# Second layer's message stage reordered at both ends, W4 by chunk, last dense product by weight halves, and routed one-hots made sooner, in a four-layer graph network kernel

## The chip, the cores and the metric

The kernel runs on one core of one Trainium2 chip. The metric is the device time of one execution in microseconds (us), lower is better. A core has five engines with queues of their own that run in order: PE (matrix products), DVE (VectorE), ACT (ScalarE), POOL (GpSimd) and SP (SyncE, which here issues DMAs). They meet only at semaphores.

## What is computed

384 nodes of 512 features and 6144 edges pass through four pairs of a graph layer and a feed-forward layer, each added to `x`. All is fp32. The change touches the first feed-forward layer (eight experts, two for each node), the second graph layer, the third feed-forward layer (again eight experts, with a capacity) and the feed-forward part of the fourth graph layer. The second graph layer is

```python
def mish(x): return x * jnp.tanh(jax.nn.softplus(x))
edge_feat = jnp.concatenate([x[src], x[dst], edge_attr], axis=-1)
h = mish(edge_feat @ W1 + b1)
messages = mish(h @ W2 + b2)
agg = jax.ops.segment_sum(messages, dst, num_segments=x.shape[0])
u = mish(jnp.concatenate([x, agg], axis=-1) @ W3 + b3)
y = x + u @ W4 + b4                    # then a layer norm
```

The feed-forward part of the fourth graph layer is `gelu(x1 @ W_ffn1 + b) @ W_ffn2 + b`, with 1024 hidden features.

## The kernel before

One program writes out every engine's queue by hand; the order of the code is the order of each queue. There is no scheduler. Three stages matter.

**Routed experts (first and third feed-forward layer).** A router gives each node two experts. To gather the nodes of each expert, PE multiplies the node rows with one-hot matrices. The rows come in a high part (ACT, `gather_nodes` L833) and a low part, what the high one leaves of fp32 (DVE, L1314); the one-hots (DVE, L1309, tile `tabs`) come in groups of 512 columns, four in the first layer and two in the third. On DVE `places` (L1297 to L1301) works out each node's place, and ends with a copy of the coefficients that PE has turned (`coefT`, L1301). In the first layer PE then adds the experts' biases (L2060), DVE adds them to `x` (L1361), and PE waits for that before the gather (L1883).

**Message stage (second graph layer).** The edges go in 12 blocks of 512, each of four tiles of 128 edges. POOL gathers a tile's source rows into a ring of 12 tiles (L691) and adds the destination rows by a second gather (L698); SP loads the block's edge features (`load_attr`, L536), as soon as DVE has used the ones before. For tile `s` of block `i` there follow:

- PE `attr_product` (L2150, L2151) and DVE `add_attr` (L1462): edge features times W1, added to the ring's tile. For blocks from 2 on all of these share one PSUM bank, so each product waits for the addition before it.
- mish of the tile, "z": ACT tanh and arctan (L888, L894, one activation table), then sine (L900, another table; L928 and L932 are the table loads), and DVE `mish_out` (L1497).
- PE `turn_hidden` (L2158, transposes) and DVE `take_turned` (L1467, a copy).
- PE `message` (L1831, with W2), DVE `mish_input` (L1482, adds b2), and mish again, "m", on ACT and DVE.
- ACT `message_high` (L923) and DVE `message_low` (L1504) split the message; DVE `message_onehot` (L1473) marks its destinations; PE `aggregate` (L2172) adds it to its nodes.

In round `i` ACT does the z of block `i+2` and the m of block `i` together, first all tanh and arctan, then `attr_high(i + 5)` (L916, the high part of edge features to come), then one table load, then all sines. DVE's round begins with `take_turned(i)`; in round 0 it has, behind the last `mish_input`, `attr_low(4)`, `attr_low(5)` (L1454), and then `mish_out` of m. A load of edge features waits for the `attr_low` before it, so in round 0 `attr_low(4)` releases the load that `attr_high(5)` waits for.

Before round 0 PE makes the products of the nodes with the first half of W3 (`known_part`, L1831 and DVE L1490), in the banks that hold block 0's `attr_product`; each waits for the addition of one of these. After the last block PE turns the sums, multiplies with the second half of W3, mish gives "u" (all four tiles together, two table loads L941 and L944), and W4's 12 matmuls (three node tiles by four chunks) wait for all of u. The third feed-forward layer follows.

**Last dense product (fourth graph layer).** PE makes eight products with `W_ffn1`, ACT gelu (L1070), then 24 matmuls with `W_ffn2`, three node tiles by eight chunks, once all four loads of `W_ffn2` have come. Two of these loads go to slots that `W_ffn1` held (SP, L601).

`keep_going(n, at)` (L1804) is n matmuls of zeros, whose result nobody reads, ahead of a transposition.

## Time and profile before

| | us |
|---|---|
| median of 3 runs | 1691.61 (1690.76 to 1701.41) |
| the profiled execution | 1690.71 |
| its span, first to last instruction | 1688.7 |

Times in rows are us from the span's start, and in part 5 of the page the mean is in ns. A row of the timeline has the start, the time until the last of the row's instructions ended, engine, line, operation, output and inputs with shapes, and how many; in brackets the engine's idle time before it and what released it. An fp32 matmul shows as two records, so "x32" are 16 matmuls.

### The profile page before, as it was taken

The page shows a single profiled execution, that of the slowest core. Times are in us where ns is not written, and L with a number is a line of the kernel's source. Part 1 is how long each engine was busy: PE and PEld are TensorE (multiplying, and loading weights), DVE is VectorE, ACT ScalarE, POOL GpSimd, SP SyncE. Part 2 cuts the span into 40 slices and gives each one's busy share as a digit, 9 for nine tenths or more (in the row PEclk, how much of TensorE's full clock was granted, in tenths as well). Part 3 has the DMA queues.
Part 4 walks back from the last instruction along what each step waited for, and adds up shares of the span by engine and source line. Part 5 has one row for each costly group of instructions (what it writes and reads, how often), then busy time and mean ns, then how long its engine had stood idle before and what let it go on. Part 6 is the DMA issues. An engine that isn't in the chain of part 4 may idle for free.

```text
span 1688.7 us, 18163 instructions
## 1 busy us (share of the span) xinstructions
PE 1491.5 (88%) x6037; PEld 903.4 (53%) x6038; DVE 847.8 (50%) x1775; ACT 582.7 (35%) x1261; POOL 433.9 (26%) x386
## 2 busy tenths in 40 slices
PE   6998888969899999787999998799776999898999
PEld 3455444737666766344555555456344644774444
DVE  2477674854344333345677663543585222771442
ACT  1155442612232212057778763222081210431000
POOL 1367774010212102353455300101000000740100
PEclk9999999969999999998999999899976999999999
DMA  8897774313788543763455400402001244730122
GB/s 322 314 343 236 224 238 153 150 50 115 254 287 293 177 144 124 227 128 83 98 107 127 79 1 25 187 19 94 1 1 38 99 157 168 218 105 25 50 77 92
DMA packets 115500, 237.68 MB, mean 141 GB/s; under 512 B 13648, under 2 KB 52176, under 8 KB 114656
## 3 DMA queue, kind: packets, MB, share of 16 engines
q0 software_dynamic: 33024, 100.88, 21.2%
q1 hardware_dynamic: 72816, 117.03, 20.2%
q10 hardware_dynamic: 9584, 18.79, 3.2%
q8 instruction: 43, 0.70, 0.2%
q14 instruction: 33, 0.27, 0.0%
HBM read 212.09 MB, written 24.58 MB: 140 GB/s over the span
## 4 chain that ended last, share of the span: by engine, by line
PE 63%; DVE 16%; DMA 7%; issue 5%; ACT 4%; POOL 4%; DVEq 0%; SPq 0%; ACTq 0%; POOLq 0%
PE bank L1831 19%; PE bank L2085 8%; PE bank L2385 5%; PE bank L2098 4%; PE bank L2342 4%; PE bank L2234 3%; PE bank L1989 2%; PE bank L1883 2%; POOL edge_rows L649 2%; DMA edge_rows<-pair_logits_odd 2%; PE bank L2247 2%; PE bank L2119 2%; DVE work L1497 1%; DMA edge_rows<-edge_destination_rows,dstc 1%; PE bank L1931 1%
## 5 line engine op out<-in xcount | busy, mean ns | idle before, releaser
L1831 PE MATMUL bank<-wring,hold 128*128 128x512 f32 x384 | 174.7, 602 | 16.7 <-DVE hold L1467 16.7
L630 POOL TENSOR_TENSOR rstd<-varp,half 128x1 f32<-128x1 f32 x36 | 29.0, 806 | 482.4 <-DVE varp L1089 482.4
L1831 PE MATMUL bank<-wring,xT 128*128 128x512 f32 x288 | 129.4, 608 | 7.9 <-DMA wring<-in_L_gnn_Ww 4.5
L1831 PEld LDWEIGHTS bank<-wring,hold 128*128 128x128 f32 x384 | 72.7, 192 | 98.7 <-issue 74.7
L791 ACT ACTIVATE leak<-bank 128x512 f32<-128x512 f32 x96 | 52.1, 595 | 140.8 <-PE bank L1980 140.8
L1831 PEld LDWEIGHTS bank<-wring,xT 128*128 128x128 f32 x288 | 55.8, 195 | 78.4 <-issue 74.3
L679 POOL TENSOR_TENSOR early_rows<-early_rows,work 128x1536 f32<-128x1536 f32 x8 | 27.4, 3428 | 271.7 <-DVE work L1380 271.7
L1989 PE MATMUL bank<-leak,wsel 128*8 128x256 f32 x384 | 93.3, 399 | 0.4 <-DVE logit L1161 0.4
L2385 PE MATMUL bank<-wring,xT 128*128 128x512 f32 x192 | 87.5, 602 | 0.0
L698 POOL DMA_INDIRECT ring<-message_destination_rows,dstc x48 | 80.3, 1674 | 15.6 <-issue 14.3
L1804 PE MATMUL bank<-iota,zeros 128*128 128x384 f32 x246 | 83.8, 500 | 0.0
L691 POOL DMA_INDIRECT ring<-message_source_rows,srcc x48 | 50.1, 1044 | 127.9 <-PE bank L2158 99.4
L1980 PE MATMUL bank<-ident,edge_rows 128*128 128x128 f32 x384 | 54.9, 288 | 30.0 <-DVE edge_rows L1145 30.0
L1143 DVE TENSOR_TENSOR edge_rows<-edge_rows 128x1024 f32<-128x1024 f32 x48 | 58.4, 1217 | 40.5 <-DMA edge_rows<-edge_destination_rows,dstc 40.5
L1411 DVE SCALAR_TENSOR_TENSOR big<-bank,b1e,big 128x128 f32<-128x128 f32 (+1 forms) x64 | 24.5, 382 | 101.7 <-ACT big L859 101.6
L2085 PE MATMUL bank<-big,wring 128*128 x384 | 66.5, 311 | 9.6 <-issue 9.6
L2085 PEld LDWEIGHTS bank<-big,wring 128*128 128x128 f32 x384 | 57.6, 199 | 24.1 <-issue 21.7
L727 POOL DMA_INDIRECT big<-relation_rows,rrow x48 | 49.9, 1039 | 66.8 <-DMA relation_rows<-big 52.5
L1980 PEld LDWEIGHTS bank<-ident,edge_rows 128*128 128x128 f32 x384 | 43.0, 145 | 43.2 <-DVE edge_rows L1145 31.6
L859 ACT ACTIVATE big<-bank,b1e 128x128 f32<-128x128 f32 (+1 forms) x64 | 25.1, 392 | 118.8 <-PE bank L2085 118.7
L1804 PEld LDWEIGHTS bank<-iota,zeros 128*128 128x128 f32 x246 | 48.0, 197 | 33.8 <-issue 4.6
L649 POOL DMA_INDIRECT edge_rows<-edge_source_rows,srcc x48 | 49.4, 1029 | 62.8 <-DMA edge_source_rows<-node_rows 46.7
(358 smaller groups left out, 3229.4 us busy)
## 6 DMA issues: line engine op xcount, KB each, us to landing
wring<-in_L_ffn_W SPq DMA_DIRECT2D x64, 512.0 KB, 4.7
more<-in_L_ffn_W SPq DMA_DIRECT2D x48, 512.0 KB, 7.5
wring<-in_L_ffn_experts SPq DMA_DIRECT2D x16, 512.0 KB, 4.4
quantized_rows<-early_rows POOLq DMA_DIRECT2D x8, 768.0 KB, 8.9
wring<-in_L_gnn_W SPq DMA_DIRECT2D x12, 512.0 KB, 5.7
early_rows<-quantized_rows SPq DMA_DIRECT2D x8, 768.0 KB, 11.5
pair_logits<-leak ACTq DMA_DIRECT2D x3, 1536.0 KB, 12.0
pair_logits_odd<-leak ACTq DMA_DIRECT2D x3, 1536.0 KB, 14.3
```

What stands on the lines that cost most here:

```text
L649: pool.indirect_dma_start(out=edge_rows[:, e % RING0, w, :], out_offset=None, in_=rows0[w], in_offset=bass.IndirectOffsetOnAxis(ap=nodes[: ...
L698: pool.indirect_dma_start(out=ring1[:, slot, :], out_offset=None, in_=rows1[1], in_offset=bass.IndirectOffsetOnAxis(ap=dstc[:, n:n + 1], a ...
L791: last = act.activation(leak[:, e // 2 % 2, 4 * half:4 * half + 4, e % 2 * P:(e % 2 + 1) * P], bank[2 * (e % 2) + half][:, :].rearrange("p ...
L1143: dve.tensor_tensor(z, z, edge_rows[:, slot, 1, :], ALU.add).then_inc(z_sum, 1)
L1804: pe.matmul(bank[at][:, 0:NODES], zeros[:, :], iota[:, :], start=True, stop=True)
L1831: last = pe.matmul(out, lhs(k), rhs(k), start=(k == 0), stop=(k == n - 1))
L1980: last = pe.transpose(bank[2 * (e % 2) + h // 4][:, h % 4 * P:(h % 4 + 1) * P], edge_rows[:, e % RING0, 0, h * P:(h + 1) * P], ident[:, :])
L1989: last = pe.matmul(bank[4][0:HEADS, 0:2 * P], wsel[:, h, :], leak[:, p % 2, h, :], start=(h == 0), stop=(h == HEADS - 1))
L2085: last = pe.matmul(out, slots[j // 2, q][:, k, j % 2 * P:(j % 2 + 1) * P], rhs, start=(k == 0), stop=(k == KT - 1))
L2098: last = pe.matmul(bank[b][:, :], act2[:, j % 2, i * P:(i + 1) * P], slots[j // 2, 2][:, j % 2, :], start=(j == 0), stop=(j == JT0 - 1), s ...
L2342: last = pe.matmul(bank[t][:, :], lhs, part[:, n % 4, :], start=(n, p) == (0, 0), stop=(n, p) == (ET - 1, 1), skip_group_check=True)
L2385: last = pe.matmul(bank[2 + n % 6][:, :], tile(xT, k, t), wslot(slot, 2)[:, k % 2, :], start=(k == 0), stop=(k == KT - 1))
```

## The change

In the first and third feed-forward layer, DVE makes the low parts before it waits for the places (`split_low`), and the first group of one-hots (`place_group`) before it adds the expert biases to `x`, in the third layer also before it copies `coefT`. PE's first gather group no longer waits for that addition; the second does.

In the message stage PE makes the known parts in banks 4 to 7, without a wait, directly behind block 0's `attr_product`. DVE takes known part and addition by turns. Eight matmuls of zeros stand ahead of block 0's transposes. In round 0 PE goes by turns through `attr_product(2, s)` and `message(0, s)`, DVE does `attr_low(4)` early, and DVE's `take_turned(1)` stands behind the last `mish_input` and ahead of `mish_out` of m. The last block's m is done in two halves on ACT and DVE, and so is u; W4 goes first over the chunks 0 and 1 of all node tiles, then over 2 and 3. The last dense product does the chunks 0 to 3 of two node tiles first, then the rest.

```diff
@@ ACT, message stage @@
-            for i in range(-2, NB):
+            for i in range(-2, NB - 1):
...
+            for half in range(2):
+                nc.scalar.preload_act_table_set("sigmoid_and_others")
+                mish_angles(m_tiles(NB - 1)[2 * half:2 * half + 2])
+                if half:
+                    for s in range(2):
+                        message_high(NB - 1, s)
+                nc.scalar.preload_act_table_set("trig_and_small")
+                for tile in m_tiles(NB - 1)[2 * half:2 * half + 2]:
+                    mish_weight(tile)
+            for s in range(2, SUB):
+                message_high(NB - 1, s)
             turn(yT)
-            nc.scalar.preload_act_table_set("sigmoid_and_others")
-            hidden_tiles = [("u", 0, s) for s in range(KT)]
...
+            for half in range(2):
+                hidden_tiles = [("u", 0, s) for s in range(2 * half, 2 * half + 2)]
+                nc.scalar.preload_act_table_set("sigmoid_and_others")
...
@@ DVE, first feed-forward layer (the third has split_low and the groups alike) @@
+            def split_low(r):
+                s = r.sem
+                for t in range(NT):
+                    dve.wait_ge(s["split_high"], t + 1)
+                    dve.tensor_tensor(xsplit[:, 1, t, :], xn[:, t, :], xsplit[:, 0, t, :], ALU.subtract).then_inc(s["split_low"], 1)
...
             normalized(coef[:, :, :], sm(1), 0.0)
+            split_low(routed0)
             dve.wait_ge(pos_g, 1)
...
-            places(1, sm(2))
+            places(sm(2))
+            take_coef(1)
+            place_group(routed0, 0)
             for t in range(NT):
                 dve.wait_ge(b2_g, t + 1)
                 dve.tensor_tensor(x[:, t, :], x[:, t, :], bank[4 + t][:, :], ALU.add).then_inc(expert_added, 1)
-            gather_nodes(routed0)
+            for g in range(1, routed0.groups):
+                place_group(routed0, g)
@@ DVE, message stage @@
+            dve.wait_ge(rows0_written[0], 32 * NT)
             for s in range(SUB):
+                known_part(s)
                 add_attr(0, s)
...
                 for s in range(SUB):
-                    if m_now:
+                    if i != 1:
                         take_turned(i, s)
                 if z_in:
                     add_attr(i + 2, 0)
+                if i == 0:
+                    attr_low(4)
...
+                for s in range(SUB):
+                    if i == 0:
+                        take_turned(1, s)
                 if i + 5 <= NB:
                     attr_low(i + 5)
...
+            mish_out(("m", NB - 1, 0))
+            mish_out(("m", NB - 1, 1))
+            mish_input(("m", NB - 1, SUB - 1))
+            for half in range(2):
+                if half:
+                    mish_out(("m", NB - 1, 2))
+                    mish_out(("m", NB - 1, 3))
+                for s in range(2 * half, 2 * half + 2):
+                    message_low(NB - 1, s)
+                for s in range(2 * half, 2 * half + 2):
+                    message_onehot(NB - 1, s)
@@ PE, routed gather @@
                     pe.wait_ge(s["place_ready"], g + 1)
+                    if g == 1:
+                        pe.wait_ge(coefT_r, n)
+                        pe.wait_ge(expert_added, NT)
...
-            pe.wait_ge(expert_added, NT)
-            gather_nodes(routed0)
+            gather_nodes(routed0, 1)
@@ PE, message stage @@
             for m in range(KT):
-                pe.wait_ge(z_sum, ET + m + 1)
-                product(bank[m][:, 0:NODES], lambda k: weight(("w3",), k)[:, m * P:(m + 1) * P], lambda k: xT[:, k, :], KT, mish_g)
+                product(bank[4 + m][:, 0:NODES], lambda k: weight(("w3",), k)[:, m * P:(m + 1) * P], lambda k: xT[:, k, :], KT, mish_g)
             for s in range(SUB):
+                pe.wait_ge(m_in, s + 1)
                 attr_product(1, s)
+            pe.wait_ge(z_sum, ET + 1)
+            keep_going(8, at=0)
...
-                    if 0 < i and i + 2 < NB:
+                    if i + 2 < NB:
                         attr_product(i + 2, s)
                     if i < NB:
                         message(i, s)
...
-            pe.wait_ge(mish_r, 2 * ET + KT)
-            for t in range(NT):
-                product(bank[4 + t][:, :], lambda k: tile(hidT, k, t), lambda k: weight(("w4",), k), KT, node_g)
+            for half in range(2):
+                pe.wait_ge(mish_r, 2 * ET + 2 * half + 2)
+                for t in range(NT):
+                    for k in range(2 * half, 2 * half + 2):
+                        last = pe.matmul(bank[4 + t][:, :], tile(hidT, k, t), weight(("w4",), k), start=(k == 0), stop=(k == KT - 1),
+                                         skip_group_check=True)
+                    if half:
+                        last.then_inc(node_g, 1)
@@ PE, last dense product: second3(t, half) is the four chunks of one half @@
-            for c in range(4):
-                arrived("wf2", c)
+            arrived("wf2", 0)
+            arrived("wf2", 1)
+            pe.wait_ge(gelu_r, 4)
+            for t in range(2):
+                second3(t, 0)
+            arrived("wf2", 2)
+            arrived("wf2", 3)
             pe.wait_ge(gelu_r, 8)
-            for t in range(NT):
-                product(bank[4 + t][:, :], lambda k: tile(hidT, k, t), lambda k: weight(("wf2",), k), 8, node_g)
+            for t in range(2):
+                second3(t, 1)
+            for half in range(2):
+                second3(2, half)
```

The rows that follow are the engines' queues as they are written, in order; the line numbers of the changed kernel are its own. First, DVE at the end of round 0 of the message stage, before (`work<-bank,rows` is `mish_input`, `attrs` is `attr_low`, `work<-work,mtm` is `mish_out` of m, `hold` is `take_turned(1)`):

```order
L1462 TENSOR_TENSOR ring<-ring,bank 128x512
L1482 TENSOR_TENSOR work<-bank,rows 128x512
L1454 TENSOR_TENSOR attrs<-attr,attrs 64x512 x2
L1497 TENSOR_TENSOR work<-work,mtm 128x512 x4
L1467 COPY hold<-bank 128x4x128 x4
```

and the same place of DVE's queue now:

```order
L1481 TENSOR_TENSOR ring<-ring,bank 128x512
L1501 TENSOR_TENSOR work<-bank,rows 128x512
L1486 COPY hold<-bank 128x4x128 x4
L1473 TENSOR_TENSOR attrs<-attr,attrs 64x512
L1516 TENSOR_TENSOR work<-work,mtm 128x512 x4
```

The copies for block 1 have moved ahead of block 0's second mish, and one of the two `attr_low` has left for the round's start.

Second, ACT at the last block's m, before (L888 tanh, L894 arctan, L900 sine, `mh` the high parts):

```order
L888 ACTIVATE mtm<-work 128x512
L894 ACTIVATE mtm<-mtm 128x512
L888 ACTIVATE mtm<-work 128x512
L894 ACTIVATE mtm<-mtm 128x512 x2
L932 ACT_TABLE_LOAD
L900 ACTIVATE mtm<-mtm 128x512 x4
L923 ACTIVATE mh<-work 128x512 x4
```

and now:

```order
L888 ACTIVATE mtm<-work 128x512 x2
L894 ACTIVATE mtm<-mtm 128x512 x2
L946 ACT_TABLE_LOAD
L900 ACTIVATE mtm<-mtm 128x512 x2
L941 ACT_TABLE_LOAD
L888 ACTIVATE mtm<-work 128x512 x2
L894 ACTIVATE mtm<-mtm 128x512 x2
L923 ACTIVATE mh<-work 128x512 x2
L946 ACT_TABLE_LOAD
```

Two sines and two high parts come before the other two, at two table loads more; u has the same pattern.

Third, DVE ahead of the first layer's gather, before (`tabs<-xn,tabs` the low parts, `tabs<-iota,small` the one-hots):

```order
L1293 TENSOR_TENSOR coef<-small 128x24
L1354 COPY small<-bank 128x24
L1355 CAST crowd<-bank 128x8
L1297 SCALAR_TENSOR_TENSOR small<-small 128x24
L1298 TENSOR_SCALAR small<-small 128x24
L1299 COPY stats<-stats 128x1
L1301 COPY coefT<-bank 8x384
L1361 TENSOR_TENSOR x<-x,bank 128x512 x3
L1309 TENSOR_SCALAR tabs<-iota,small 128x256 x6
L1314 TENSOR_TENSOR tabs<-xn,tabs 128x512 x3
L1309 TENSOR_SCALAR tabs<-iota,small 128x256 x18
```

and now:

```order
L1305 TENSOR_TENSOR coef<-small 128x24
L1312 TENSOR_TENSOR tabs<-xn,tabs 128x512 x3
L1372 COPY small<-bank 128x24
L1373 CAST crowd<-bank 128x8
L1329 SCALAR_TENSOR_TENSOR small<-small 128x24
L1330 TENSOR_SCALAR small<-small 128x24
L1331 COPY stats<-stats 128x1
L1325 COPY coefT<-bank 8x384
L1319 TENSOR_SCALAR tabs<-iota,small 128x256 x6
L1379 TENSOR_TENSOR x<-x,bank 128x512 x3
L1319 TENSOR_SCALAR tabs<-iota,small 128x256 x18
```

The low parts stand ahead of the wait for the places (the first COPY), the first six one-hots ahead of the additions.

## Rows read from the trace of the kernel before

**Rows 1.** The page, part 4: shares of the chain that ended last, by engine.
```profile
PE 63%; DVE 16%; DMA 7%; issue 5%; ACT 4%; POOL 4%; DVEq 0%; SPq 0%; ACTq 0%; POOLq 0%
```

**Rows 2.** Timeline, first feed-forward layer, from the places to the gather.
```profile
368.21 0.18 DVE L1354 COPY small<-bank 128x24 f32<-128x24 f32 x1 [3.31 <-PE bank L1859]
...
370.77 5.48 PE L2060 MATMUL bank<-b2e,coefT 8*128 8x512 f32 x6 [0.71 <-DVE coefT L1301]
...
378.47 1.88 DVE L1314 TENSOR_TENSOR tabs<-xn,tabs 128x512 fp32r<-128x512 f32 x3
...
380.61 23.87 PE L1883 MATMUL bank<-tabs 128*128 128x512 f32 x96 [4.36 <-DVE tabs L1314]
```

**Rows 3.** Windows: start:end, length, busy and count by engine, PEclk, DMA share, GB/s.
```profile
380.60:384.60 4.00, 3.99 (x10) 3.14 (x11) 4.00 (x17) 0.60 (x1) 0.00 (x0) 0.51 0.00 0
...
772.40:777.80 5.40, 5.39 (x7) 2.35 (x8) 5.40 (x10) 4.46 (x7) 0.00 (x0) 0.57 0.44 90
...
1033.40:1036.40 3.00, 2.98 (x7) 2.40 (x8) 0.96 (x3) 0.00 (x0) 0.00 (x0) 0.50 0.03 5
```

**Rows 4.** Timeline, start of the message stage, rounds 0 and 1.
```profile
729.39 1.54 POOL L698 DMA_INDIRECT ring<-message_destination_rows,dstc  x1 [0.30 <-issue]
...
737.65 14.00 PE L1831 MATMUL bank<-wring,hold 128*128 128x512 f32 x32 [3.17 <-DVE hold L1467]
...
742.47 1.54 POOL L698 DMA_INDIRECT ring<-message_destination_rows,dstc  x1 [0.30 <-issue]
...
759.87 0.69 DVE L1454 TENSOR_TENSOR attrs<-attr,attrs 64x512 fp32r<-64x512 f32 x1
...
766.66 0.63 ACT L916 ACTIVATE attrs<-attr 128x512 fp32r<-128x512 f32 x1 [4.00 <-DMA attr<-in_attrT]
...
772.41 6.00 PE L1831 MATMUL bank<-wring,hold 128*128 128x512 f32 x8 [9.71 <-DVE hold L1467]
...
790.17 0.69 DVE L1482 TENSOR_TENSOR work<-bank,rows 128x512 f32<-128x512 f32 x1 [2.29 <-PE bank L1831]
795.07 2.55 DVE L1497 TENSOR_TENSOR work<-work,mtm 128x512 f32<-128x512 f32 x4 [1.25 <-ACT mtm L900]
```

**Rows 5.** The tile ring, 700 to 775 us: its DMAs from issue to landing.
```profile
DMA to landing us min/median/max: 3.9/4.9/6.3
```

**Rows 6.** The chain that ended last, 680 to 1100 us: start, length, what.
```profile
814.12 0.70 DVE work L1482
...
957.36 5.46 PE bank L2172 x24
...
1033.42 7.18 PE bank L2172 x24
...
1044.62 10.57 PE bank L1831 x32
```

**Rows 7.** Timeline of PE, the last aggregate.
```profile
1033.42 0.80 PE L2172 MATMUL bank<-mh,em 128*128 128x512 f32 x1 [4.24 <-DVE em L1473]
```

**Rows 8.** Timeline, from u to W4.
```profile
1057.17 1.28 ACT L944 ACT_TABLE_LOAD   x1
1058.46 1.76 ACT L900 ACTIVATE mtm<-mtm 128x384 f32<-128x384 f32 x4
...
1061.13 13.56 PE L1831 MATMUL bank<-wring,big 128*128 128x512 f32 x24 [5.95 <-DVE big L1497]
```

**Rows 9.** Timeline, third feed-forward layer, from the places to the gather.
```profile
1298.45 0.18 DVE L1686 COPY small<-bank 128x24 f32<-128x24 f32 x1 [2.47 <-PE bank L1859]
...
1301.49 0.55 DVE L1301 COPY coefT<-bank 8x384 f32<-8x384 f32 x1 [0.96 <-PE bank L1866]
...
1306.58 12.55 PE L1883 MATMUL bank<-tabs 128*128 128x512 f32 x48 [5.19 <-DVE tabs L1314]
```

**Rows 10.** Timeline, last dense product.
```profile
1540.29 0.88 SPq L601 DMA_DIRECT2D wring<-in_L_gnn_W_ffn  x2
...
1545.60 22.27 PE L1831 MATMUL bank<-wring,big 128*128 128x512 f32 x48 [5.35 <-DMA wring<-in_L_gnn_W_ffn]
```

More of the change, by code:

```diff
@@ L1293, in normalized, with place_group, take_coef, places @@
                 step(dve.tensor_tensor(dst, src, across(small1[:, 1, :]), ALU.mult))
-            def places(n, mask):
+            def split_low(r):
[3 more added lines that the diff above has]
+                    dve.tensor_tensor(xsplit[:, 1, t, :], xn[:, t, :], xsplit[:, 0, t, :], ALU.subtract).then_inc(s["split_low"], 1)
+            def place_group(r, g):
+                w = r.width
+                for e in range(g * 512 // w, (g + 1) * 512 // w):
+                    for t in range(NT):
+                        last = dve.tensor_scalar(r.place[:, t, e * w:(e + 1) * w], iota[:, 0:w], small[:, 5, t * 8 + e:t * 8 + e + 1], None, ALU.is_equal)
+                last.then_inc(r.sem["place_ready"], 1)
+            def take_coef(n):
+                dve.wait_ge(coefT_g, n)
+                step(dve.tensor_copy(coefT[:, :], bank[7][0:8, 0:NODES]), coefT_r)
+            def places(mask):
                 step(dve.scalar_tensor_tensor(sm(5), sm(4), 1.0, mask, ALU.add, ALU.mult))
@@ L1521, in _ @@
                 add_attr(1, s)
[L1522 to L1523 removed]
+            for i in range(NB - 1):
+                z_in = i + 2 < NB
                 for s in range(SUB):
[L1525 removed]
+                    if i != 1:
                         take_turned(i, s)
@@ L1554, in _ @@
             turn(yT)
-            for m in range(KT):
+            for m in range(3):
                 mish_input(("u", 0, m))
-            for m in range(KT):
+            for m in range(2):
+                mish_out(("u", 0, m))
+            mish_input(("u", 0, 3))
+            for m in range(2, KT):
                 mish_out(("u", 0, m))
@@ L1690, in _ @@
             normalized(coef[:, :, :], sm(3), 1e-9)
-            places(2, sm(6))
-            gather_nodes(routed2)
+            places(sm(6))
+            place_group(routed2, 0)
+            take_coef(2)
+            for g in range(1, routed2.groups):
+                place_group(routed2, g)
             experts2()
@@ L2198, in _ @@
                         message(i, s)
-                for s in range(SUB):
-                    if i == 0:
-                        attr_product(2, s)
                 for s in range(SUB):
```

66 lines of the change are left out of this document (29 added, 37 removed).

## The prediction

> **What bounds the kernel now.** I read the shares of the chain that ended last first [rows 1]: PE 63%, DVE 16%, DMA 7%. PE leads, but more than a third of the chain is something that PE waits for, so a reordering can gain only where PE stands idle at an edited place. So I went through the timeline of each edited stage and looked at the idle time in brackets before PE's rows: 4.36 us before the first layer's gather [rows 2], 3.17 and 9.71 before the messages of rounds 0 and 1 [rows 4], 4.24 before the last aggregate [rows 7], 5.95 before W4 [rows 8], 5.19 before the third layer's gather [rows 9] and 5.35 before the last dense product [rows 10]. Last I read windows of the granted clock behind such gaps: 0.51, 0.57 and 0.50 [rows 3], that is mostly 1.2 GHz and not 2.4, so a gap costs more than its length. The steady rounds of the message stage aren't edited.
>
> **The change part by part.** The unit for PE: an fp32 record of 512 columns at the full clock is 0.43 us (14.00 over 32, less the last one's tail [rows 4]), a message of 8 records 3.44, a pair of `attr_product` records 0.46 (two of 5.46 over 24 [rows 6]), a record of 384 columns 0.33 (10.57 over 32 [rows 6]). All moved times stand in the time of the one profiled execution (1690.7, which is its span of 1688.7 and 2.0 around it, and 0.9 under the median).
>
> *First layer's gather.* The low parts, 1.88, go into a wait of DVE of 3.31 for PE's positions [rows 2], so they cost nothing; uncovered they would cost 1.88. The first six one-hots go to where DVE waits for the bias products, which occupy PE from 370.77 to 376.25. So the gather starts at 376.25 and not at 380.61: 4.36. Its first 4.00 us ran at 0.51 of the clock [rows 3], a loss of 2.0; now it follows the bias products without a gap, but these run at the lower level too (5.48 for six records), so I take half of it back, 1.0, between 0 and 2.0. The new wait, for the addition to `x`, stands before the second group; the first lasts 6 us (a quarter of 23.87), the addition ends a microsecond after the last bias product. **5.4**, from 2.5 to 6.4.
>
> *Start of the message stage.* The known parts (32 records, 10.6 us at the full clock) and the zeros (16, 5.3 us) now run while the ring's rows still arrive. What is late next is the eighth tile: DVE's copies for block 0 stand behind its addition. Its gather was issued at 729.39 [rows 4], lands 4.9 later at the median, 3.9 to 6.3 at the ends [rows 5], so at 734.3; an addition and one copy later, at 735.6, `message(0, 0)` can begin (before 737.65). Were the zeros at the lower clock, the transposes behind them would end after 735 and cost 1 to 2.
>
> Block 0 is then bound by PE: four messages and three pairs, 4 x 3.44 + 3 x 0.46 = 15.1, so the last `mish_input` begins at 750.7. The tiles that it adds for block 2 are there: the twelfth is issued at 742.47 and lands at 747.4. From the last `mish_input` to the first `mish_out` of m a round takes 4.90 (790.17 to 795.07 [rows 4]). In round 0 it took more, since `attr_high(5)` stood before the sines and waited until 766.66 for a load that `attr_low(4)`, at 759.87, had released; `attr_low(4)` now comes behind block 0's copies and the ninth tile's addition, at about 738 (a gather 3.3 later than the eighth's), and the load that it releases, there some 6 us later, no longer holds ACT at 752. So `mish_out` begins at 755.6.
>
> In round 1 the copies for block 1 are done by then, so its first message is too. From `mish_out` to the next round's last `mish_input` a steady round takes 19.05 (795.07 to 814.12 [rows 4, 6]); four copies, 2.5 like the four passes of this size at 795.07, fall out: 16.5. The last `mish_input` of round 1 begins at 772.1, before at 790.17: 18.1. The rounds after it repeat the old ones. Off this goes the clock: PE is idle for some 4 us before `message(0, 0)`. After 3.17 it kept 2.4 GHz (0.43 a record), after 4.24 it ran for 3.00 us at 0.50 [rows 3, 7], after 9.71 8 records took 6.00 and not 3.44 [rows 4]. So nothing, or 1.5 to 2.5; I take 1.6, as the gap is nearer to 4.24. **16.5**, from 12.5 (the clock 2.5, the eighth tile 1.4 late, round 1 not shortened by all of 2.5) to 18.5.
>
> *Last block.* PE has aggregated block 10 at 1029.18 (1033.42 less 4.24). By then the first two tiles of block 11 are split, as their sines no longer wait for the last two. For the last two ACT has the first two high parts before its table load and two sines behind it, where it had four sines, so their `mish_out` ends about as before; but DVE then has two low parts, 0.6 each, fewer before the one-hot: the third tile is ready at 1033.4 - 1.3 = 1032.1. PE needs it at 1029.2 + 2.7 = 1031.9. So PE ends at 1029.2 + 5.46 + 0.2 = 1034.9 and not at 1040.60 (1033.42 + 7.18 [rows 6]): **5.6**, from 4.2 (everything of ACT 1.4 late) to 5.9.
>
> *u and W4.* The second half of W3 ends at 1055.19 (1044.62 + 10.57). Two u are done by then: their table load needn't wait for two more of W3's products (5.2), so it comes at 1052.0 and not at 1057.17; with 1.28 for it, two sines (0.9, half of 1.76 [rows 8]) and a multiplication of 0.6 they are there at 1054.8. So 12 records of W4 follow at once, until 1060.4. For the other two u ACT goes on from 1054.2 with a load, tanh and arctan (the last at 1057.3, as the fourth product of W3 comes late), a load and two sines, and they are there at 1060.1; the other 12 records end at 1065.6, before at 1074.69 (1061.13 + 13.56). The additions of DVE behind u (six, like the pass of 0.69 at 790.17 4.3 us) end at 1064.4 and hide. **8.9**, from 6 (u 3 us later) to 9.3. The next layer's loads start with W4's last record, so they move along; W4's own load starts at the aggregate's end and has 20 us.
>
> The Trainium skill (page "ScalarE: Activation LUTs", section "What ACT_TABLE_LOAD costs") counts a drain of about 1.38 us besides the load of 1.28 for every switch of tables. The four added switches would then take back 5.5 in all. This trace doesn't have it: a load at 1057.17 of 1.28 and the sine at 1058.46 [rows 8].
>
> *Third layer's gather.* The low parts go into a wait of 2.47 [rows 9]; the first one-hots no longer wait 0.96 for `coefT` nor for its copy, 0.55. 1.88 + 1.6: **3.5**, from 1.5 to 3.6. The second group has the first one's 6 us to cover that copy.
>
> *Last dense product.* Two loads of `W_ffn2` are issued at 1540.29 and end PE's wait of 5.35 [rows 10]; the other two chunks, so four of eight, are there. Now 16 records, 6.9 us, run in that wait. 48 records are 20.6, from 1540.25: 1560.9, before 1567.87. **7.0**, from 5.3 (the wait alone) to 7.2.
>
> Sum: 5.4 + 16.5 + 5.6 + 8.9 + 3.5 + 7.0 = 46.9. 1690.7 - 46.9 = 1643.8; between that and the same from the median, 1644.7, I take 1644.
>
> **The rivals.**
> - *The start stays at the lower clock.* If the drop before `message(0, 0)` lasted through block 0, its messages took 13.8 us more: the start gives 4, the time is 1656. For it: the gap of 4 us. Against it: behind each gap in rows 3 the clock was back within 3 to 5.4 us of work. 0.10.
> - *A table switch also drains ACT.* Then the aggregate's third tile and the second half of u are each 2.8 late: 5.5 off, 1649. For it: the queue holds four more loads. Against it: rows 8. It is the rule of the Trainium skill named above. 0.04.
> - *The last dense product doesn't get ahead*, because its first chunks come late as well: 7.0 off, 1651. Against it: only two loads are issued at 1540.29. 0.03.
> - *The ring of gathers becomes the bound, and the kernel slower.* Blocks 1 to 11 run about 17 us sooner, the gathers don't. POOL's pace is 3.3 us a tile (four from 729.39 to 742.47), 13 a block against a round of 24 (19.05 + 4.90). If a gather took more than twice that once PE and DVE are busier, 7.2 a tile, each of ten rounds would lose 4.7 and the gain would be gone; at 8 a tile the rounds last 32, the time is 1644 + 80 = 1724. Only the shared DMA engines speak for it; 13 against 24 speaks against. 0.02.
>
> **How the numbers follow.** The forecast has 0.72, and 1640 to 1649 as its own range. More gain than that has 0.04 (every upper bound at once is 51, 1640, so only with something unseen), several terms short together 0.05. The lower bounds add up to 32, 1659, but not all fall together. From 1637 to 1656 hold the forecast, the two small rivals and half of the first. One per cent, about what a measurement of this kernel can tell from no change, is 17 us: faster than 1674.7 are all but the last rival and part of the unnamed losses, 0.95; within 0.03; slower 0.02.
>
> **What would show it.** In the changed profile: a gather that begins within 0.5 us of the last bias product; the first message near 735.6 less 5.4, the first message of round 1 some 19 us sooner than its 772.41 beyond the 5.4; the last `mish_input` of round 1 some 16.5 sooner beyond them, and rounds of 24 us after it; no idle of PE above 1 us in the last aggregate and before W4; 48 records without a gap in the last dense product. The prediction is wrong if a message round after the second is longer than before, if PE waits between the two halves of W4, or if POOL's gathers end DVE's waits in rounds 2 to 9.

## The result, and the profile after

The changed kernel takes 1645.52 us at the median of 4 runs (1643.01 to 1654.89), the kernel before 1691.18 (1688.66 to 1701.41): a ratio of 0.9725, 95% interval 0.9693 to 0.9757, so 45.7 us faster where 46.7 were forecast (1690.7 to 1644). The profiled execution took 1646.38, its span is 1644.5. The chain that ended last has hardly other shares than before [rows 1], so it doesn't say where the time went:

```profile
PE 63%; DVE 15%; DMA 6%; POOL 6%; issue 5%; ACT 4%; DVEq 0%; SPq 0%; ACTq 0%; POOLq 0%
```

The timeline of the kernel after, at the places of [rows 2, 4, 7 to 10] (line numbers are those of the changed kernel; `message` and the other products are L1874):

```profile
368.25 5.48 PE L2105 MATMUL bank<-b2e,coefT 8*128 8x512 f32 x6 [0.71 <-DVE coefT L1325]
373.66 24.21 PE L1928 MATMUL bank<-tabs 128*128 128x512 f32 x96
...
724.46 1.62 POOL L698 DMA_INDIRECT ring<-message_destination_rows,dstc  x1 [0.30 <-issue]
...
729.72 0.69 DVE L1481 TENSOR_TENSOR ring<-ring,bank 128x512 f32<-128x512 f32 x1 [1.21 <-DMA ring<-message_destination_rows,dstc]
730.55 0.77 PE L2194 MATMUL bank<-w1hi,attrs 128*128 128x512 f32 x1 [3.97 <-DVE ring L1481]
731.54 6.14 PE L1874 MATMUL bank<-wring,hold 128*128 128x512 f32 x8
...
749.43 0.69 DVE L1501 TENSOR_TENSOR work<-bank,rows 128x512 f32<-128x512 f32 x1 [2.62 <-PE bank L1874]
750.10 0.98 POOL L691 DMA_INDIRECT ring<-message_source_rows,srcc  x1 [7.79 <-PE bank L2202]
754.32 2.50 DVE L1516 TENSOR_TENSOR work<-work,mtm 128x512 f32<-128x512 f32 x4 [1.09 <-ACT mtm L900]
757.56 0.77 PE L2194 MATMUL bank<-w1hi,attrs 128*128 128x512 f32 x1 [2.52 <-DVE ring L1481]
758.54 4.59 PE L1874 MATMUL bank<-wring,hold 128*128 128x512 f32 x8
771.15 0.69 DVE L1501 TENSOR_TENSOR work<-bank,rows 128x512 f32<-128x512 f32 x1 [2.28 <-PE bank L1874]
...
1013.41 0.50 PE L2216 MATMUL bank<-mh,em 128*128 128x512 f32 x1 [0.36 <-DVE em L1492]
1020.46 10.56 PE L1874 MATMUL bank<-hold,wring 128*128 128x384 f32 x32 [1.14 <-ACT hold L749]
1027.85 1.28 ACT L956 ACT_TABLE_LOAD   x1
1029.14 0.94 ACT L900 ACTIVATE mtm<-mtm 128x384 f32<-128x384 f32 x2
1030.87 10.64 PE L2259 MATMUL bank<-wring,big 128*128 128x512 f32 x24
...
1269.60 12.52 PE L1928 MATMUL bank<-tabs 128*128 128x512 f32 x48 [1.76 <-DVE tabs L1319]
...
1502.94 20.76 PE L2415 MATMUL bank<-wring,big 128*128 128x512 f32 x48
```

The idle time ahead of the first gather, of W4 and of the last dense product is gone, and the last aggregate has 0.36 of its 4.24. Ahead of `message(0, 0)` the gap has grown from 3.17 to 3.97. POOL waits 7.79 us for a slot of the ring at 750.10, and the seven rounds after round 1 take 23.7 to 24.0 each, before and after, so the ring of gathers has not become the bound. The rows of before and after give what each term was worth: how much the changed kernel's lead grew over that stretch. The stretches between them, which no edit touches, changed the lead by 0.3 at most, up or down.

| term | forecast | trace |
|---|---|---|
| up to `coefT`, where no edit had yet gained anything (370.17 to 367.65) | 0 | 2.5 |
| first layer's gather, by its end (404.48 to 397.87, less the 2.5) | 5.4 | 4.1 |
| start, by round 1's last `mish_input` from the stage's first product (686.84 to 790.17, so 103.3; now 680.57 to 771.15, so 90.6) | 16.5 | 12.75 |
| last block | 5.6 | 5.3 |
| u and W4 | 8.9 | 9.0 |
| third layer's gather | 3.5 | 3.5 |
| last dense product | 7.0 | 7.0 |
| all (span 44.2) | 46.9 | 44.2 |

The windows of after (PE alone: start:end, length, busy and count, granted clock, DMA share, GB/s) show the clock in the two terms that fell short:

```profile
361.60:366.00 4.40, 4.01 (x18) 0.50 0.01 2
...
371.00:373.70 2.70, 2.70 (x5) 0.50 0.00 0
373.70:377.00 3.30, 3.30 (x9) 0.50 0.00 0
377.00:380.00 3.00, 3.00 (x12) 0.79 0.00 0
...
730.50:733.50 3.00, 2.95 (x5) 0.50 0.91 196
...
757.50:760.00 2.50, 2.44 (x4) 0.50 0.91 178
```

The clock is at 1.2 GHz through the places and the bias products and for the gather's first 3.3 us, as if the gap ahead of the gather [rows 2, 3] had never been closed; and it falls behind the idle times of 3.97 and 2.52 in rounds 0 and 1.

### The profile page after: what moved, and what is told of

It reads as the page before. It is cut to its first block, busy times and chain, and to the rows that moved or that the text cites. A ratio compares the mean times of both kernels' runs of the same rounds, so it can differ in the third digit from the quotient of the medians.

```text
span 1644.5 us, 18201 instructions
## 1 busy us (share of the span) xinstructions
PE 1485.9 (90%) x6053; PEld 901.2 (55%) x6054; DVE 849.7 (52%) x1775; ACT 588.6 (36%) x1265; POOL 431.5 (26%) x386
## 4 chain that ended last, share of the span: by engine, by line
PE 63%; DVE 15%; DMA 6%; POOL 6%; issue 5%; ACT 4%; DVEq 0%; SPq 0%; ACTq 0%; POOLq 0%
PE bank L1874 16%; PE bank L2129 8%; PE bank L2449 5%; PE bank L2142 4%; PE bank L2390 4%; PE bank L2282 3%; POOL edge_rows L649 3%; PE bank L1928 2%; PE bank L2034 2%; DMA edge_rows<-pair_logits_odd 2%; PE bank L2295 2%; PE bank L2163 2%; DVE work L1516 2%; DMA edge_rows<-edge_destination_rows,dstc 1%; PE bank L1976 1%
## 5 line engine op out<-in xcount | busy, mean ns | idle before, releaser
L1874 PE MATMUL bank<-wring,hold 128*128 128x512 f32 x384 | 176.2, 605 | 4.0 <-DVE hold L1486 4.0
L1874 PE MATMUL bank<-wring,xT 128*128 128x512 f32 x288 | 129.7, 609 | 7.4 <-DMA wring<-in_L_gnn_Ww 4.0
L1874 PEld LDWEIGHTS bank<-wring,hold 128*128 128x128 f32 x384 | 73.6, 194 | 85.0 <-issue 74.1
L1874 PEld LDWEIGHTS bank<-wring,xT 128*128 128x128 f32 x288 | 55.9, 195 | 78.0 <-issue 74.0
L1847 PE MATMUL bank<-iota,zeros 128*128 128x384 f32 x262 | 88.8, 497 | 0.0
L698 POOL DMA_INDIRECT ring<-message_destination_rows,dstc x48 | 80.2, 1671 | 16.9 <-issue 14.3
L691 POOL DMA_INDIRECT ring<-message_source_rows,srcc x48 | 50.8, 1059 | 113.5 <-PE bank L2202 84.9
L859 ACT ACTIVATE big<-bank,b1e 128x128 f32<-128x128 f32 (+1 forms) x64 | 25.1, 392 | 118.9 <-PE bank L2129 118.7
L2025 PEld LDWEIGHTS bank<-ident,edge_rows 128*128 128x128 f32 x384 | 42.5, 144 | 42.7 <-DVE edge_rows L1157 30.2
## 6 DMA issues: line engine op xcount, KB each, us to landing
pair_logits_odd<-leak ACTq DMA_DIRECT2D x3, 1536.0 KB, 14.3
```

Of the source, the lines that this page charges most:

```text
L698: pool.indirect_dma_start(out=ring1[:, slot, :], out_offset=None, in_=rows1[1], in_offset=bass.IndirectOffsetOnAxis(ap=dstc[:, n:n + 1], a ...
L1847: pe.matmul(bank[at][:, 0:NODES], zeros[:, :], iota[:, :], start=True, stop=True)
L1874: last = pe.matmul(out, lhs(k), rhs(k), start=(k == 0), stop=(k == n - 1))
L2025: last = pe.transpose(bank[2 * (e % 2) + h // 4][:, h % 4 * P:(h % 4 + 1) * P], edge_rows[:, e % RING0, 0, h * P:(h + 1) * P], ident[:, :])
```

## The experiments

Times are medians; each ratio is to the kernel before, run beside it (1690.35 for runs 1 to 4, 1694.46 for low_back, bias_later, busy_route and early_message, 1691.94 for turned_back, u_whole and combined, 1690.73 for combined_4), with its 95% interval. What is called a stretch is read from the timeline of each run's one profiled execution, whose time can lie several us from the median.

**1 to 3. One part alone, on the kernel before.** *front_alone* has the start of the message stage; its core:

```diff
-                    if m_now:
+                    if m_now and i != 1:
                         take_turned(i, s)
...
+                if i == 0:
+                    attr_low(4)
...
+            pe.wait_ge(z_sum, ET + 1)
+            keep_going(8, at=0)
```

> Only the start of the message stage is changed. If its term is what the changed kernel's trace shows (the last mish_input of round 1 12.75 us sooner), the time is 1691.2 - 12.8 = 1678.4, ratio 0.992, and that row begins near 777.4 where the kernel before has 790.17. If the forecast's 16.5 was right for this part and another part of the change took something back, the time is 1674.7, ratio 0.990, and the row begins near 773.7. If the forecast was wrong through the clock alone, message(0, 0) takes some 6 us for its 8 records here too.

1673.47, ratio 0.9894 (0.9861 to 0.9928). The first message of round 0, and the message of round 1 that follows an idle time of 2.52:

```profile
735.39 4.72 PE L1833 MATMUL bank<-wring,hold 128*128 128x512 f32 x8
...
760.53 3.60 PE L1833 MATMUL bank<-wring,hold 128*128 128x512 f32 x8
```

The stretch from the stage's first product to round 1's last `mish_input` is 89.06 (684.52 to 773.58), so 14.3 off, between the two expectations. The time and the row at 773.58 are those of the second one, but 2.3 of that row's lead stood already at the stage's first product. `message(0, 0)` took 4.72, not 6. Against the 6.14 of after that is 1.4 of the 1.5 by which the two stretches differ. In round 1 the clock didn't fall, and yet its stretch from `mish_out` to the last `mish_input` is as long as in after (16.8), where the same message took 4.59: the fall in round 1 cost the changed kernel nothing.

*ends_alone* has the last block, u and W4 (diff as in the change).

> Only the last block, u and W4 are changed. By the rows of both traces: last block 5.3 and u with W4 9.0, so 14.3 off: 1676.9, ratio 0.9915. Rival: a part of it is there only because the block before comes sooner; then it is under 12, above 1679.

1677.0, ratio 0.9924 (0.9897 to 0.9950). From the first aggregate to the third layer's router it needs 482.6 where before had 496.4 (788.55 to 1271.11; 789.57 to 1285.95): 13.8 off.

*routed_last_alone* has the two gathers and the last dense product.

> Only the two routed gathers and the last dense product are changed. By the rows of both traces: 4.1 for the first layer's gather, 3.5 for the third layer's, 7.0 for the dense product, so 14.6 off: 1676.6, ratio 0.991. If the half of the clock's loss that the forecast took back at the first gather (1.0) was there after all, 1675.3. If the three single kernels together give 41.7 (with front_alone and ends_alone), the parts add up and the 2.5 that the changed kernel was ahead before any edited place is not the change's.

1674.62, ratio 0.9910 (0.9876 to 0.9943). From the router to the gather's end it is 42.5 (before 46.5), from the third layer's router to its gather 17.1 (20.6), from there to the end 375.3 (382.1): 4.0, 3.5 and 6.8. The bias products took 5.48 here too, so the 1.0 of the clock was not there.

By traces the three are worth 14.3 + 13.8 + 14.3 = 42.4, by medians 16.9 + 13.4 + 15.7 = 46.0, where the whole change has 45.7. So the parts add up, as far as intervals of some 5 us on each of these medians can tell, and nothing shows that one takes back from another. The time from the first layer's edge products to its router, which no edit touches, lay between 278.8 and 286.1 us in the fourteen profiles of this study, at 285.8 in before and 283.0 in after; the 2.5 in the first row of the table comes from this.

**4. *busy_start*: zero products in the idle time ahead of the first message.**

```diff
                     if i < NB:
                         turn_hidden(i, s)
+                if i == 0:
+                    pe.wait_ge(z_sum, ET + SUB + 1)
+                    keep_going(5, at=4)
```

> The changed kernel with ten more zero products on PE (3.3 us) between the transposes of block 0 and its first message, where PE was idle for 3.97 us. They are work for nothing and change no result. If that idle time is what lowered the clock, message(0, 0) takes 3.6 us and not 6.14, the last mish_input of round 0 begins 2.5 sooner against the transposes of block 0 (25.1 before and 22.6 now, from 724.32), and the time is 1645.5 - 2.5 = 1643.0. Rival: the messages of block 0 start slowly for another reason (their weights, or the ring's transfers running beside them); then message(0, 0) still takes about 6 us and the time stays at 1645.5.

1644.75, ratio 0.9746 (0.9710 to 0.9783): the time can't be told from the changed kernel's. Its timeline:

```profile
722.73 3.49 PE L1847 MATMUL bank<-iota,zeros 128*128 128x384 f32 x10 [0.78 <-DVE ring L1481]
727.90 0.47 PE L2194 MATMUL bank<-w1hi,attrs 128*128 128x512 f32 x1 [1.67 <-DVE ring L1481]
728.44 3.67 PE L1874 MATMUL bank<-wring,hold 128*128 128x512 f32 x8
...
751.98 0.47 PE L2194 MATMUL bank<-w1hi,attrs 128*128 128x512 f32 x1 [2.53 <-DVE ring L1481]
```

`message(0, 0)` takes 3.67 where it took 6.14, and from it to the last `mish_input` of round 0 it is 15.41 and not 17.89: the 2.5 that was expected. From the stage's first product to that `mish_input` it is 66.5, in after 68.9, and the 2.3 are still there at the end of round 1 (88.25 and 90.58). Against the transposes, as the expectation has it, the gain is only 0.9 (24.2 and 25.1, not 22.6), since the transposes stood 1.4 sooner in this run and the message still waited for the eighth tile. That tile came 1.2 us later after its gather than in after (6.46 and 5.26), but the gather had gone out 0.6 sooner. The median, 0.8 below after's, can't confirm the 2.3.

The other profiles point the same way, with a spread. In the six further ones that keep the changed order, with 3.1 to 6.0 us of idle time there, the first message takes 4.58 to 6.11. In early_message, combined and combined_4, where it follows without idle time, it takes 3.70. But in the order of before, 3.2 us of idle time left it at 3.70 in all three profiles. And behind the idle time of 2.53 in round 1 the clock did not fall here. So the idle time is what the first message's slow start comes from, but such a time doesn't lower the clock in every run.

**5, 6. Undoing one piece of the start.** *low_back* puts `attr_low(4)` back behind round 0's last `mish_input`.

> The changed kernel with attr_low(4) back behind block 0's last mish_input (and behind block 1's copies). Theory: in round 0 of the kernel before, ScalarE waited in attr_high(5) for the load that attr_low(4) releases. Then mish_out of block 0's messages comes some 12 to 13 us after the last mish_input of round 0 and not 4.9, the whole stage runs 7.6 us later, and the time is 1645.5 + 7.6 = 1653. Rival: the load is there in time anyway, since nothing else uses that queue by then; mish_out stays 4.9 behind and the time at 1645.5.

1655.75, ratio 0.9762 (0.9722 to 0.9802). ACT's row in its timeline:

```profile
758.49 0.63 ACT L916 ACTIVATE attrs<-attr 128x512 fp32r<-128x512 f32 x1 [6.77 <-DMA attr<-in_attrT]
```

`mish_out` comes 11.8 behind the last `mish_input` (749.33 to 761.10), in after 4.9: 6.9 us, near the 7.6, and PE is then idle for 7.00 in round 1, where the next message takes 5.93. So the theory holds for ACT's wait. The whole start is only 5.2 longer than in after (95.8 and 90.6), as the first message came 2.1 sooner in this run. The median is 10.2 later, and what lies beyond the 5.2 stays open.

*turned_back* puts block 1's `take_turned` back at the start of round 1.

> The changed kernel with block 1's four copies (take_turned) back at the start of round 1, behind mish_out of block 0's messages. Theory: they are 2.5 us of VectorE on the path from mish_out to the last mish_input of round 1, so that stretch is 19.3 and not 16.8, round 1 and all behind it come 2.5 later, the time is 1648. And message(1, 0) waits for them, so PE is idle in round 1 for some 5 us more, and the lower clock may add 1 to 2.5. Rival: the stretch is bound by ScalarE's sines of block 2; then it stays 16.8.

1654.31, ratio 0.9778 (0.9740 to 0.9816), more than the expected 1648. From `mish_out` to the last `mish_input` of round 1 it is 20.10 (758.57 to 778.67), in after 16.83: 3.3, with the first message of round 1 late by an idle time of 5.86 and slow (5.20). The other 4.6 of its profiled start are not the edit's: the node tables took 3.0 more (clock at 0.50 from 680 to 686 us), and the eighth tile came 1.6 later. Whether all four of its runs were late by such chance stays open.

**7. *u_whole*: u in one piece, W4 still by chunk.**

```diff
-            for half in range(2):
-                hidden_tiles = [("u", 0, s) for s in range(2 * half, 2 * half + 2)]
-                nc.scalar.preload_act_table_set("sigmoid_and_others")
+            nc.scalar.preload_act_table_set("sigmoid_and_others")
+            hidden_tiles = [("u", 0, s) for s in range(KT)]
...
```

> The changed kernel with u in one piece again (four angles, one table switch, four sines, four multiplications), and W4 still by chunk. By the rows of before and after, u in halves and W4 by chunk gave 9.0 together: 5.95 of waiting and 3.0 of W4 at the lower clock. Theory: the halves of u make nearly all of it. Then PE waits some 4.7 us ahead of W4 (1.2 less than before, since W4's first half needs only two of u), its first records run at the lower clock, W4 ends 7 to 8 us later against the second half of W3, the time is 1653. Rival: W4 by chunk alone makes most of it: the wait is under 2 us and the time under 1649.

1655.25, ratio 0.9781 (0.9742 to 0.9820). Its timeline:

```profile
1022.54 10.56 PE L1870 MATMUL bank<-hold,wring 128*128 128x384 f32 x32 [1.14 <-ACT hold L749]
1038.11 12.63 PE L2255 MATMUL bank<-wring,big 128*128 128x512 f32 x24 [5.02 <-DVE big L1515]
```

From the second half of W3 to the end of W4 it is 28.2, in after 21.1 and before 30.1: the halves of u are worth 7.1 of the 9.0, given W4 by chunk, and W4 by chunk alone 1.9.

**8, 9. The clock in the first layer.** *bias_later* puts the bias products behind the gather's first group.

```diff
                     if g == 1:
                         pe.wait_ge(coefT_r, n)
-                        pe.wait_ge(expert_added, NT)
+                        if n == 1:
+                            for t in range(NT):
+                                pe.matmul(bank[4 + t][:, :], coefT[:, t * P:(t + 1) * P], b2e[:, 0, :], start=True, stop=True).then_inc(b2_g, 1)
```

> The changed kernel with the first layer's bias products (8 rows of weights, six records) behind the first group of the gather and not ahead of it. In the changed kernel they take 5.48 us at the lower clock, and the gather's end comes 31.1 us after the start of coef's transposes. Theory: products with 8 rows of weights leave the clock where it is, full ones raise it. Then the gather starts 1.7 us after the transposes, is at the lower clock for its first 3 to 5 us as now, the bias products then take 2.6, and the gather ends 28.5 after the transposes: 2.6 us off the time, 1643. Rival: the clock comes back a certain time after it fell, whatever PE does; then the gather's first group is at the lower clock for all of some 10 us, and the end comes 31.5 after the transposes: no gain.

1648.07, ratio 0.9724 (0.9693 to 0.9755). Its timeline and windows:

```profile
366.07 7.53 PE L1932 MATMUL bank<-tabs 128*128 128x512 f32 x24 [0.99 <-DVE tabs L1319]
373.53 2.84 PE L1923 MATMUL bank<-b2e,coefT 8*128 8x512 f32 x6
376.30 18.24 PE L1932 MATMUL bank<-tabs 128*128 128x512 f32 x72
```

```profile
374.00:377.00 3.00, 3.00 (x9) 0.96 0.00 0
377.00:380.00 3.00, 3.00 (x9) 0.50 0.00 0
380.00:384.00 4.00, 4.00 (x19) 0.98 0.00 0
```

The first group brings the clock up, and the bias products take 2.84. But behind them, with PE busy all the time, the clock falls again for three us. So the end comes 30.3 after coef's transposes (31.1 in after), not 28.5: 0.9 gained, which the median doesn't show. Neither theory had this: full products raise the clock, and the bias products don't merely leave it where it is, they can be followed by a fall.

*busy_route* has zero products in the three waits of the routing.

```diff
             router(0)
+            keep_going(4, at=4)
             positions(1)
+            keep_going(1, at=4)
             turn_coef(1)
+            keep_going(1, at=4)
```

> The changed kernel with zero products of full width in the three waits of PE in the first layer's routing: 8 behind the router's product, 2 behind the positions, 2 behind coef's transposes. They are work for nothing and change no result. If the waits are what lowers the clock there, the positions (4.0 us of PE) run at twice the clock, the bias products take 2.7 and not 5.48, the gather 21.9 and not 24.2: about 6.5 off, 1639. Rival: the products of 8 columns lower it whatever stands ahead of them; then the bias products still take 5.48, and the zeros gain nothing or cost up to 0.7.

1643.2, ratio 0.9709 (0.9681 to 0.9737). By its windows the clock stayed up through the bias products and on into the gather:

```profile
368.00:371.00 3.00, 2.98 (x7) 1.00 0.00 0
371.00:374.00 3.00, 3.00 (x14) 1.00 0.00 0
```

From the router to the gather's end it was 36.2 where after has 42.5: 6.3, as the theory had it. But the median is only 2.3 below after's, where the profiled execution (1637.57) is 8.8 below; and see the last run.

**10 to 12. A better start.** *early_message* lets the first message go ahead of the eighth tile; its core:

```diff
+                if i == 0:
+                    for s in range(SUB):
+                        message(0, s)
+                        if s < 3:
+                            attr_product(2, s)
...
+            take_turned(0, 0)
             attr_low(3)
-            for s in range(SUB):
-                add_attr(1, s)
+            add_attr(1, 0)
+            take_turned(0, 1)
...
```

> The changed kernel with block 0's first message ahead of block 2's first attribute product, block 0's copies on VectorE among block 1's additions and not behind them, and block 2's attribute products in banks 4 to 7. So the first message no longer waits for the eighth tile. Theory: message(0, 0) starts 46.0 us after the stage's first product (now 51.0), right behind the transposes and at the full clock; the last mish_input of round 0 comes at 62.6 (now 68.9, with zeros ahead of the message 66.5), held by the twelfth tile; round 1 follows, and the time is 1645.5 - 6 = 1639.5. Rival: round 1 doesn't start sooner, as something else holds it (the tiles of block 2, or ScalarE's sines for block 1); then the gain is under 2.

1640.45, ratio 0.9704 (0.9676 to 0.9732). Its timeline:

```profile
723.03 3.70 PE L1880 MATMUL bank<-wring,hold 128*128 128x512 f32 x8
...
738.94 0.69 DVE L1501 TENSOR_TENSOR work<-bank,rows 128x512 f32<-128x512 f32 x1
...
745.65 2.50 DVE L1516 TENSOR_TENSOR work<-work,mtm 128x512 f32<-128x512 f32 x4 [1.25 <-ACT mtm L900]
```

The stage's first product is at 676.13: the first message comes 46.9 behind it, without idle time ahead and at the full clock, the last `mish_input` of round 0 62.8 behind it (46.0 and 62.6 were expected). `mish_out` then takes 6.7 and not 4.9, for ACT is without a break from 733.4 on: 4.2 of the 6 are left at the end of round 1 (86.4, after 90.6).

*combined* adds to it busy_route with one zero product fewer behind the router, block 1's first two additions ahead of block 0's `mish_out` on DVE (so that ACT can start sooner in round 0), another order of POOL's gathers (ten of source rows ahead of the first of destination rows), and, in round 1, the second message ahead of the second attribute product.

> early_message and busy_route (one zero product less behind the router) together, and three orders besides: in round 1 the second message ahead of the second attribute product; block 1's first two additions on VectorE ahead of block 0's mish_out; ten source gathers ahead of the destination rows and dst 5 to 7 ahead of further sources. Theory: busy_route gives 6.3 in the first layer as its trace showed; early_message 4.2 at the last mish_input of round 1 as its trace showed; in round 0 ScalarE was its bound (mish_out 6.7 behind the last mish_input), and it starts some 2 us sooner; in round 1 PE's wait of 4.34 and the lower clock behind it go, 3.2. In all 1645.5 - 15.7 = 1630. Rival: ScalarE and VectorE hold rounds 0 and 1 at what early_message has, then 1645.5 - 10.5 = 1635. Slower than 1640 only if the zeros or the gathers come to wait for one another.

1644.54, ratio 0.9715 (0.9683 to 0.9747). The start is 82.3, 8.3 shorter than in after, where 9.4 of the expected 15.7 were the start's. But the bias products began to lose the clock midway (3.88), so from the router to the gather's end it was 39.1, and two places without an edit, behind the second layer and in the third, each took some 3 us more. The second of them, in the third layer, by its timeline and windows:

```profile
1273.86 2.84 PE L1955 MATMUL bank<-b2e,coefT 8*128 8x512 f32 x6
1276.63 1.30 PE L1967 MATMUL bank<-big,wring 128*128 128x128 f32 x6
```

```profile
1272.00:1275.00 3.00, 3.00 (x21) 1.00 0.00 0
1275.00:1278.00 3.00, 3.00 (x12) 0.84 0.02 5
1278.00:1281.00 3.00, 3.00 (x12) 0.59 0.00 0
```

Again the clock falls behind six bias products, with PE busy throughout. In after the same instructions kept it (0.94 for the first six `big` records, here 1.30). All this is from the profiled execution, which took 1637.65. Why the median lies 6.9 above it, over the 1640 that the expectation set as a limit, is not shown.

*combined_4* has all 8 zeros behind the router.

> The kernel 'combined' with the two zero products behind the first layer's router that it had left out (8, as in busy_route). Combined's front was 8.3 us shorter than the changed kernel's, its routing 3.4, and its trace lost 3.1 us to the lower clock at each of two places that no edit touches. Theory: with 8 zeros the bias products stay at the full clock, router to gather's end is 36.2 us as in busy_route (39.1 in combined), the front is 82.3 again, and where neither of the two drops falls the time is 1630. Rival: whether the clock falls behind such narrow work is chance from run to run; then router to gather's end is again near 39 and the time again near combined's 1644.

1643.3, ratio 0.9711 (0.9684 to 0.9739). Its start is 82.8, so that gain was there again. The routing isn't: the same zeros as in busy_route, and the bias products took 5.48:

```profile
361.51 5.47 PE L1854 MATMUL bank<-iota,zeros 128*128 128x384 f32 x8
...
371.74 5.48 PE L2115 MATMUL bank<-b2e,coefT 8*128 8x512 f32 x6
```

From the router to the gather's end it was 42.7, as without zeros. Behind the router the clock was down already (5.47 for eight zeros, where ten took 3.49 in busy_start). Then it came back, and PE's products for the places took 2.3 (2.1 in busy_route, 4.0 in after). But it fell again ahead of the bias products, with PE idle for no more than 0.34 us between. Both of the other places lost their 3 us here too. So the rival holds, and the 6.3 of busy_route can't be counted on: the waits are not what lowers the clock there, or not alone. None of these three versions, nor busy_route, is measurably faster than the changed kernel, as their intervals overlap with its own; that the start gains 4.2, 8.3 and 7.8 is read from one profile each.

## Why the prediction was right, and where not

The time was right to 1.5 us, but two terms were too large, and a chance made up for half of them.

- *Last block, u and W4, third gather, last dense product*: 25.0 forecast, 24.8 in the trace. PE is fed at once wherever the working said so. `u_whole` shows that u's halves are the main cause of the 9.0. The Trainium skill (page "ScalarE: Activation LUTs", section "What ACT_TABLE_LOAD costs") would have each switch cost a drain of 1.38 besides; the trace disagrees: the arctan ahead ends at 1027.83, the load of 1.28 starts at 1027.85 and the sine at 1029.14. By their own rows the last block comes to 5.7 (1040.60 less 1034.9) and u with W4 to 9.1 (1074.69 less 1065.6), where the sum has 5.6 and 8.9; that changes nothing in the account.
- *First layer's gather*, 5.4 forecast, 4.1 in the trace and 4.0 in routed_last_alone. The gap of 4.36 went, as forecast. The step that failed is "so I take half of it back, 1.0": the gather was as slow at its start as before, for the gap was not the only thing that lowered the clock there. The clock had been at 0.50 since the places, and the bias products, though without a gap, didn't bring it up.
- *Start of the message stage*, 16.5 forecast, 12.75 in the trace, 14.3 in front_alone. The mechanism held step by step: `mish_out` 4.89 behind the last `mish_input` (4.90), 16.83 on to the next (16.5), and each undone piece gave time back (6.9 and 3.3). Two sizes were off. First "`message(0, 0)` can begin at 735.6": that is 48.8 behind the stage's first product, and it began 51.0 behind it, no sooner than before (50.8). The eighth gather was issued 1.3 later in the profiled run (43.9 against 42.6 behind the first product), it took 5.3 and not 4.9, and between the addition and the message stand the two products of `attr_product`, which I had not counted. What is late next was named rightly, and its time not: the seven other profiles that keep this order have the first message 48.9 to 55.6 behind. Second, the clock: 1.6 forecast, and 2.5 measured in round 0 (6.14 against 3.6; nothing with zeros ahead of the message). The slow message of round 1 (4.59) cost nothing, as front_alone and busy_start show. With 0.3 more for block 0's products (15.4 in busy_start, 15.1 forecast) and 0.3 more for round 1's stretch (16.8, 16.5) this makes up the term: 2.2 + 0.9 + 0.3 + 0.3 is the missing 3.7. For the same reasons the first message of round 1 came 14.7 sooner against the stage's first product (70.9, before 85.6) and not the "some 19" that were to show the forecast right.
- These two terms fell short by 5 us. Against that, after's profile was 2.5 ahead by the unedited first-layer edge products, which is chance, and the medians lie 0.5 above before's profiled execution (1691.18, 1690.71) and 0.9 below after's (1645.52, 1646.38).
- The rivals: the ring waits for PE, not PE for the ring; ACT's loads don't drain; the dense product gets ahead. The lower clock at the start came, but for 3 us and not the whole block.

## What to carry to other kernels

Where PE waits for a chain over ACT and DVE, or for loads, half of that done first closes the gap if PE then has that half's work to do; it was worth 5 to 9 us at each of three places here, and the sums over the rows came out to within 0.3 there. When the start of a pipeline is reordered, write down every instruction between the arrival that is late next and the product, and its spread from run to run: the error sat there, not in the reordering. And a gain of a few us on a path where the clock falls by chance needs several profiles; one run with 6 us to the good was not there in the next.

## What the runs showed of the hardware

- The clock can fall while PE is busy without a break. Six bias products with 8 rows of weights at the full clock were followed by some 3 us at the lower one in bias_later's first layer (0.50), and in the third layer in 4 of the 14 profiles (low_back, bias_later, combined, combined_4), where the next six records took 1.28 to 1.34; in the other 10 they took 0.94, with the same instructions. In the third layer 24 transposes stand ahead of the bias products, so what the fall hangs on was not shown.
- An idle time of 2.52 us ahead of the same product of round 1 lowered the clock in after and bias_later (4.59 and 5.29 for 8 records), and one of 2.52 or 2.53 did not in front_alone, busy_start, busy_route and u_whole (3.60).
- Such a fall cost from 1.1 us (front_alone's first message) to some 3 (from the third layer's router to the end 395.5 to 395.8 in the four runs with it, 392.1 to 392.5 in the others with both gathers changed), and nothing in round 1, where the stretch from `mish_out` to the last `mish_input` is 16.8 or 16.9 with it and without. Where it comes differs from run to run. Runs of the changed kernel lie up to 11.9 us apart; such falls and the 7 us of the first layer's edge products are of that size, but that the spread is made of them was not shown.
